# The MLP's weights loaded behind the first columns, b1 added by TensorE in graph 0, and new step orders

## What was changed

The four loads of the MLP's weights and biases move from ScalarE's queue to SyncE's, behind the eight column loads of graph 0. In graph 0, b1 is split into high and low parts, and TensorE adds it to each of the eight hidden tiles by two products with a constant 1/128; square and RMS scaling then read the PSUM bank, and four banks are used in place of three. The step lists of all engines are laid in a new order, in the head, the middle and the tail. The warm steps of the head name 31 products where they named 62; 21 of the 31 stand ahead of the first gather.

The order lists are cut here to their beginnings.

```diff
--- before.py
+++ after.py
@@ -22,17 +22,17 @@
 
 SP_HEAD = [
     "0 x 0, 0 x 1, 0 cols 0, 0 cols 1, 0 cols 2, 0 cols 3, 0 cols 4, 0 cols 5, 0 cols 6, 0 cols 7",
-    "0 weights, 0 rows 0, 0 mask, 1 x 0, 1 x 1, 1 cols 0, 1 cols 1, 0 rows 1, 0 rows 2, 0 rows 3",
-    "0 rows 4, 0 rows 5, 0 rows 6, 0 rows 7, 1 rows 0, 1 rows 1, 1 rows 2, 1 rows 3, 1 rows 4",
-    "1 rows 5, 1 cols 2, 1 cols 3, 2 x 0, 1 rows 6, 2 x 1, 1 cols 4, 1 cols 5, 1 rows 7, 1 cols 6",
-    "1 cols 7, 2 rows 0, 2 cols 0, 2 cols 1, 2 rows 1, 2 rows 2, 2 cols 2, 2 cols 3, 2 rows 3",
-    "2 cols 4, 2 rows 4, 2 cols 5, 0 store 0, 2 cols 6",
+    "0 mlpw, 0 weights, 0 rows 0, 1 x 0, 1 x 1, 0 rows 1, 0 rows 2, 0 rows 3, 0 rows 4, 0 rows 5",
+    "1 cols 0, 0 rows 6, 0 rows 7, 1 rows 0, 1 cols 1, 1 rows 1, 1 rows 2, 1 cols 2, 1 cols 3",
+    "1 rows 3, 2 x 0, 1 cols 4, 1 cols 5, 1 rows 4, 1 cols 6, 2 x 1, 1 cols 7, 1 rows 5, 1 rows 6",
+    "2 cols 0, 2 cols 1, 1 rows 7, 2 rows 0, 2 rows 1, 2 rows 2, 2 cols 2, 2 cols 3, 2 rows 3",
+    "0 mask, 2 cols 4, 2 cols 5, 0 store 0, 2 cols 6, 2 rows 4",
 ]
 
 SP_ORDER = [
-    "-1 store 1, 1 cols 7, 1 rows 5, 0 mask, 2 x 0, 2 x 1, 2 cols 0, 2 cols 1, 1 rows 6, 1 rows 7",
-    "2 rows 0, 2 rows 1, 2 rows 2, 2 cols 2, 2 cols 3, 2 rows 3, 2 cols 4, 2 rows 4, 2 cols 5",
-    "0 store 0, 2 cols 6",
+    "-1 store 1, 1 cols 7, 1 rows 5, 2 x 0, 1 rows 6, 2 x 1, 1 rows 7, 2 cols 0, 2 cols 1",
+    "2 rows 0, 0 mask, 2 rows 1, 2 rows 2, 2 cols 2, 2 cols 3, 2 cols 4, 2 rows 3, 0 store 0",
+    "2 cols 5, 2 rows 4, 2 cols 6",
 ]
...
 PE_HEAD = [
-    "0 eps 0, 0 warm 2, 0 gather 0 0 0, 0 warm 2, 0 gather 0 0 1, 0 eps 1, 0 gather 0 1 0",
-    "0 gather 0 1 1, 0 gather 0 0 2, 0 gather 0 1 2, 0 gather 0 0 3, 0 gather 0 1 3, 0 warm 2",
-    "0 mlp1 0, 0 mlp1 1, 0 mlp1 2, 0 mlp1 3, 0 mlp1 4, 0 mlp1 5, 0 mlp1 6, 0 mlp1 7, 0 fold 0",
-    "0 fold 1, 0 fold 2, 0 warm 6, 0 hidT 0, 0 warm 4, 0 fold 3, 0 hidT 1, 0 fold 4, 0 hidT 2",
-    "0 hidT 3, 0 mlp2 0, 0 warm 9, 0 hidT 4, 0 mlpT 0, 0 hidT 5, 0 mlp2 1, 0 warm 7, 0 hidT 6",
-    "0 mlpT 1, 0 hidT 7, 0 warm 1, 0 mlp2 2, 0 mlpT 2, 0 warm 3, 0 mlp2 3, 0 mlpT 3",
...
+    "0 warm 18, 0 eps 0, 0 warm 3, 0 gather 0 0 0, 0 gather 0 0 1, 0 eps 1, 0 gather 0 1 0",
+    "0 warm 1, 0 gather 0 0 2, 0 gather 0 1 1, 0 gather 0 0 3, 0 gather 0 1 2, 0 mlp1 0, 0 mlp1 1",
+    "0 mlp1 2, 0 mlp1 3, 0 gather 0 1 3, 0 warm 2, 0 mlp1 4, 0 mlp1 5, 0 mlp1 6, 0 mlp1 7",
+    "0 hidT 0, 0 hidT 1, 0 hidT 2, 0 hidT 3, 0 mlp2 0, 0 fold 0, 0 hidT 4, 0 mlpT 0, 0 hidT 5",
+    "0 mlp2 1, 0 fold 1, 0 fold 2, 0 fold 3, 0 hidT 6, 0 mlpT 1, 0 hidT 7, 0 fold 4, 0 mlp2 2",
+    "0 mlpT 2, 0 warm 1, 0 mlp2 3, 0 warm 1, 0 mlpT 3, 0 warm 1, 0 gather 1 0 0, 0 gather 1 1 0",
...
 ACT_HEAD = [
-    "0 norm 0 0, 0 input 0 0, 0 adj 0, 0 weights 0, 0 norm 0 1, 0 adj 1, 0 input 0 1, 0 norm 0 2",
-    "0 input 0 2, 0 adj 2, 0 norm 0 3, 0 input 0 3, 0 adj 3, 0 adj 4, 0 adj 5, 0 adj 6, 0 adj 7",
-    "0 weights 1, 0 gather 0 0, 0 gather 0 1, 0 square 0, 0 square 1, 0 square 2, 0 square 3",
-    "0 square 4, 0 square 5, 0 square 6, 0 sigmoid 0, 0 sigmoid 1, 0 weights 2, 0 weights 3",
-    "0 weights 4, 0 square 7, 0 sigmoid 2, 0 hidT 0, 0 sigmoid 3, 0 weights 5, 0 hidT 1",
...
+    "0 norm 0 0, 0 adj 0, 0 input 0 0, 0 norm 0 1, 0 adj 1, 0 input 0 1, 0 adj 2, 0 adj 3",
+    "0 norm 0 2, 0 adj 4, 0 input 0 2, 0 norm 0 3, 0 input 0 3, 0 adj 5, 0 adj 6, 0 adj 7",
+    "0 weights 0, 0 b1, 0 gather 0 0, 0 weights 1, 0 square 0, 0 square 1, 0 square 2, 0 square 3",
+    "0 gather 0 1, 0 sigmoid 0, 0 sigmoid 1, 0 square 4, 0 sigmoid 2, 0 square 5, 0 sigmoid 3",
+    "0 square 6, 0 square 7, 0 hidT 0, 0 hidT 1, 0 sigmoid 4, 0 sigmoid 5, 0 mlp2 0, 0 hidT 2",
...
 DVE_HEAD = [
-    "0 stats 0 0, 0 eps, 0 var 0 0, 0 stats 0 1, 0 var 0 1, 0 stats 0 2, 0 var 0 2, 0 stats 0 3",
-    "0 var 0 3, 0 input 0 0, 0 adj 0, 0 adj 1, 0 input 0 1, 0 weights 0, 0 adj 2, 0 input 0 2",
-    "0 input 0 3, 0 adj 3, 0 adj 4, 0 adj 5, 0 adj 6, 0 adj 7, 0 weights 1, 0 edge 0, 0 biases",
-    "0 gather 0 0, 1 stats 0 0, 0 gather 0 1, 0 mlp1 0, 0 mlp1 1, 0 mlp1 2, 0 mlp1 3, 0 mlp1 4",
-    "0 msq 0, 0 mlp1 5, 0 edge 1, 0 mlp1 6, 0 mlp1 7, 0 rms 0, 0 rms 1, 0 msq 1, 1 var 0 0",
-    "1 stats 0 1, 0 rms 2, 0 rms 3, 0 msq 2, 0 edge 2, 1 var 0 1, 0 weights 2, 0 hidT 0",
-    "0 weights 3, 0 weights 4, 0 weights 5, 0 hidT 1, 0 weights 6, 0 edge 3, 0 rms 4, 0 rms 5",
...
+    "0 stats 0 0, 0 var 0 0, 0 stats 0 1, 0 var 0 1, 0 stats 0 2, 0 eps, 0 var 0 2, 0 stats 0 3",
+    "0 adj 0, 0 var 0 3, 0 input 0 0, 0 adj 1, 0 input 0 1, 0 adj 2, 0 adj 3, 0 input 0 2",
+    "0 adj 4, 0 input 0 3, 0 adj 5, 0 adj 6, 0 adj 7, 0 weights 0, 0 b1, 0 gather 0 0",
+    "0 weights 1, 0 edge 0, 1 stats 0 0, 0 msq 0, 0 biases, 1 var 0 0, 0 rms 0, 0 rms 1, 0 msq 1",
+    "0 gather 0 1, 0 rms 2, 1 stats 0 1, 0 rms 3, 0 edge 1, 1 var 0 1, 0 msq 2, 0 hidT 0",
+    "0 hidT 1, 0 rms 4, 0 rms 5, 0 msq 3, 0 edge 2, 0 rms 6, 0 rms 7, 0 hidT 2, 0 hidT 3",
+    "0 weights 2, 0 mlpT 0, 0 stats 1 0, 0 var 1 0, 0 edge 3, 0 hidT 4, 0 weights 3, 0 hidT 5",
...
@@ -508,7 +506,9 @@
         ag_hi_done = sem("ag_hi_done", 6)
         ag_lo_done = sem("ag_lo_done", 6)
         hid_done = sem("hid_done", KT)
-        hid_biased = sem("hid_biased", KT)
+        b1_hi_done = sem("b1_hi_done", 0)
+        b1_ready = sem("b1_ready", 0)
+        hid_biased = sem("hid_biased", KT, 0)
         squared = sem("squared", KT)
         mseps_done = sem("mseps_done", KT // 2)
         rrms_done = sem("rrms_done", KT // 2)
@@ -559,8 +559,12 @@
             return (0, 0, None, 1, 0)[j] * parts(f, 1) + c + 1
 
 
+
+        b1_hi, b1_lo, share = h_hi[:, 0:H], h_lo[:, 0:H], h_hi[:, H:H + P]
+
+
         def mlp1_bank(f, t):
-            return bank[t % 3] if f == 0 else P_F[(2, 0, 2, 0, 2, 0, 0, 2)[t]]
+            return bank[(0, 1, 2, 5)[t % 4]] if f == 0 else P_F[(2, 0, 2, 0, 2, 0, 0, 2)[t]]
 
         def hidT_bank(f, t):
             return P_F[1 + t % 2] if f == 0 else P_F[1]
@@ -629,6 +633,14 @@
                 sp.wait_ge(out_done, nth(out_done, g, c + 1))
                 sp.dma_start(out[g, half(c), :].rearrange("(t p) d -> p t d", p=P),
                              xb[:, g % 3, tiles(c), :]).then_inc(out_stored, 16)
+
+            def load_mlp_weights(f):
+
+                sp.dma_start(raw[:, O_W1:O_W1 + H], t_in["W1"]).then_inc(mlp_w_in, 16)
+                sp.dma_start(raw[:, O_W2:O_W2 + HB * D].rearrange("p (b d) -> p b d", b=HB),
+                             t_in["W2"].rearrange("(b p) d -> p b d", p=P)).then_inc(mlp_w_in, 16)
+                for dst, name in ((b1_b, "b1"), (rms_b, "rms")):
+                    sp.dma_start(dst[:, :], t_in[name].partition_broadcast(P)).then_inc(mlp_b_in, 16)
 
             def load_weights(f):
 
@@ -649,7 +661,7 @@
                 load_w(raw[:, R_L:R_L + L * D].rearrange("p (l d) -> p l d", l=L),
                        t_in["WlT"].rearrange("l e d -> e l d"))
 
-            run(SP_HEAD, SP_ORDER, SP_TAIL, {"x": load_x, "weights": load_weights, "cols": load_cols, "rows": load_rows,
+            run(SP_HEAD, SP_ORDER, SP_TAIL, {"x": load_x, "mlpw": load_mlp_weights, "weights": load_weights, "cols": load_cols, "rows": load_rows,
                            "mask": load_mask, "store": store})
             sp.wait_ge(out_stored, nth(out_stored, B, 0))
 
@@ -708,16 +720,23 @@
                 if t == 0:
                     pe.wait_ge(w_lo_done, 1)
                     pe.wait_ge(h_new, nth(h_new, f - 1, 2))
+                if f == 0:
+                    pe.wait_ge(b1_ready, 2)
+                    if t >= 4:
+                        pe.wait_ge(hid_normed, t - 3)
+                    if t % 4 == 3:
+                        pe.wait_ge(ag_lo_done, 1)
+                    pe.matmul(mlp1_bank(f, t)[:, :], share, b1_hi, start=True, stop=False)
+                    pe.matmul(mlp1_bank(f, t)[:, :], share, b1_lo, start=False, stop=False)
                 pe.wait_ge(ag_lo_done, nth(ag_lo_done, f, 1 if t < TC else 2))
                 if f == 0:
-                    if t >= 3:
-                        pe.wait_ge(hid_biased, t - 2)
+                    pass
                 elif t == 7:
                     pe.wait_ge(mlp_biased, nth(mlp_biased, f, 1))
                 elif t >= 2:
                     pe.wait_ge(hid_biased, nth(hid_biased, f, (1, 2, 3, 4, 6)[t - 2]))
                 ns = slice(t * P, (t + 1) * P)
-                product(mlp1_bank(f, t)[:, :], (ag_hi[:, ns], ag_lo[:, ns]), w(O_W1, H), True, True
+                product(mlp1_bank(f, t)[:, :], (ag_hi[:, ns], ag_lo[:, ns]), w(O_W1, H), f > 0, True
                         ).then_inc(hid_done, 1)
 
             def hid_turn(f, t):
@@ -753,7 +772,7 @@
             def mlp_turn(f, v):
                 pe.wait_ge(mlp_biased, nth(mlp_biased, f, v + 1))
                 if f == 0:
-                    pe.wait_ge(ag_lo_done, 1)
+                    pe.wait_ge(hid_normed, KT)
                 else:
```

(52 more changed lines are left out.)

## The computation

```python
h = jnp.maximum(_layernorm(x, axis=-1), 0.0)          # before each layer
# layer 0: agg = epsilon * h + adj @ h
#          x += silu(rmsnorm(agg @ W1 + b1) * rms_weight) @ W2 + b2       (128 -> 512 -> 128)
# layer 1: y = layer_norm(h, gamma, beta)
#          x += h + relu((adj @ y) @ W_rel + b_rel + y @ W_root)
# layer 2: x += adj @ (h @ weight) + bias
# layer 3: five rounds of h = GRU(A.T @ (h @ weight[l]), h), A = (adj != 0);  x += h * mask
```

## Baseline

| | |
|---|---|
| median of three runs | 1198.52 us (1198.12 to 1201.11) |
| the profiled execution's own time | 1197.59 us |
| its span in the trace | 1195.8 us |
| TensorE busy | 1145.8 us, 96% |
| VectorE busy | 884.1 us, 74% |
| ScalarE busy | 687.2 us, 57% |
| GpSimd busy | 521.2 us, 44% |
| mean granted clock of TensorE | 0.997 |

### Its profile

One profiled execution on the slowest core, in us unless ns is written; L12 is line 12 of the kernel. 1 busy time (PEld: TensorE's weight loads), 2 busy tenths in 40 slices (PEclk: granted clock), 3 DMA queues, 4 the chain that ended last, 5 costly groups with the idle time before them and its releaser, 6 DMA issues.

```text
span 1195.8 us, 17382 instructions
## 1 busy us (share of the span) xinstructions
PE 1145.8 (96%) x5750; PEld 835.7 (70%) x5750; DVE 884.1 (74%) x2020; ACT 687.2 (57%) x1263; POOL 521.2 (44%) x522
## 2 busy tenths in 40 slices
PE   5788999999999999999999999999999999998997
PEld 4676677777777776786777777777767767676554
DVE  5978678598777887688785987778876868855545
ACT  5537564566647575475655766375754856544443
POOL 1633564345541475325652355424653146523332
PEclk9999999999999999999999999999999999999999
DMA  9235200171003500045000620026000430000000
GB/s 316 72 106 180 67 1 2 39 238 41 2 1 114 190 15 1 1 154 164 1 1 25 215 78 1 1 92 209 18 1 1 150 97 1 1 1 19 1 1 18
DMA packets 40056, 78.76 MB, mean 66 GB/s; under 512 B 4768, under 2 KB 23200, under 8 KB 39968
## 3 DMA queue, kind: packets, MB, share of 16 engines
q1 hardware_dynamic: 38864, 76.60, 19.7%
q10 hardware_dynamic: 1104, 1.05, 0.3%
HBM read 73.44 MB, written 4.19 MB: 65 GB/s over the span
## 4 chain that ended last, share of the span: by engine, by line
PE 85%; DVE 8%; ACT 3%; issue 2%; DMA 1%; POOL 0%; SPq 0%; DVEq 0%; ACTq 0%
PE bank L811 21%; PE bank L663 19%; PE bank L665 18%; PE bank L664 18%; PE bank L669 7%; DVE stats L1088 1%; PE bank L679 1%; DMA adj_rows<-in_adj_dram 1%; DVE gru_work L1225 1%; DMA adj_rows<-in_adjT_dram 1%; DVE edges L1130 1%; DVE gn_lo L1237 1%; DVE gru_work L1218 1%; ACT gru_work L1030 0%; DVE h L1232 0%
## 5 line engine op out<-in xcount | busy, mean ns | idle before, releaser
L1327 POOL TENSOR_TENSOR gru_work<-gru_work,h 128x512 f32<-128x512 f32 x80 | 104.6, 1308 | 371.3 <-ACT gru_work L1030 371.3
L811 PE MATMUL bank<-edges,gn_hi 128*128 128x512 fp8e4 x640 | 244.0, 381 | 3.9 <-DVE gn_lo L1237 3.8
L811 PE MATMUL bank<-edges,gn_lo 128*128 128x512 fp8e4 x640 | 242.8, 379 | 0.0
L663 PE MATMUL bank<-adjT_hi,fn_hi 128*128 128x512 f32 x384 | 157.4, 410 | 4.0 <-DVE adjT_lo L1136 1.6
L665 PE MATMUL bank<-adjT_lo,fn_hi 128*128 128x512 f32 x384 | 150.4, 392 | 0.0
L664 PE MATMUL bank<-adjT_hi,fn_lo 128*128 128x512 f32 x384 | 150.0, 391 | 0.0
L1300 POOL TENSOR_TENSOR rstd<-vareps,neghalf 128x4 f32<-128x4 f32 (+1 forms) x90 | 96.9, 1077 | 110.8 <-DVE vareps L1098 109.6
L811 PEld LDWEIGHTS bank<-edges,gn_hi 128*128 128x128 f16 x640 | 62.5, 98 | 89.0 <-issue 27.7
L1335 POOL TENSOR_TENSOR h_lo<-h,h_hi 128x512 fp32r<-128x512 f32 x80 | 113.7, 1421 | 6.7
L663 PE MATMUL bank<-h_hi,w_hi 128*128 128x512 f32 x240 | 104.2, 434 | 5.3 <-DVE gn_lo L1237 3.4
L811 PEld LDWEIGHTS bank<-edges,gn_lo 128*128 128x128 f16 x640 | 62.9, 98 | 61.5 <-issue 0.3
(11 more groups left out here) (130 smaller groups left out, 2699.5 us busy)
## 6 DMA issues: line engine op xcount, KB each, us to landing
adj_rows<-in_adj_dram SPq DMA_DIRECT2D x64, 512.0 KB, 3.6
adj_cols<-in_adjT_dram SPq DMA_DIRECT2D x58, 512.0 KB, 3.7
xb<-in_x_dram SPq DMA_DIRECT2D x16, 256.0 KB, 5.1
out_dram<-xb SPq DMA_DIRECT2D x16, 256.0 KB, 3.0
hid<-in_adjT_dram SPq DMA_DIRECT2D x2, 512.0 KB, 11.2
gru_work<-in_W_dram ACTq DMA_DIRECT2D x2, 256.0 KB, 6.3
adj_rows<-in_adjT_dram SPq DMA_DIRECT2D x1, 512.0 KB, 8.1
sig_or_convT<-in_adjT_dram SPq DMA_DIRECT2D x1, 512.0 KB, 12.1
```

The lines of the kernel that those rows point to most:

```text
L663: pe.matmul(ps, wh, mh, start=start, stop=False)
L811: last = pe.matmul(P_S[c][:, :], piece[:, m, :], edges[:, g % 2, m, half(c)], start=(m == 0 and piece is gn_hi), stop=(m == KT - 1 and pie ...
L1327: pool.tensor_tensor(z_t[:, c, :], z_t[:, c, :], h[:, half(c)], ALU.mult).then_inc(old_part_done, 1)
```

## Timing with the edit

Faster: a run takes 0.86% less time than it did.

The changed kernel takes 1188.70 us (median of four runs, 1187.00 to 1189.97) against 1198.37 us for the kernel before, run beside it. The ratio is 0.9914, with a 95% interval of 0.9901 to 0.9927, so about 10.3 us are gained. Times and ratios here are those of executions in the chip's fast state; one execution, of the run with the loads alone, took 6622.74 us and is left out. The profiled execution took 1189.97 us and has a span of 1188.2 us; that of before had 1195.8 us.

The account below looks back on a forecast made before the run. The prediction took TensorE to set the time, busy 911.4 of 920 us between 180 and 1100 us, with gains only where it idles, mostly at the start. Sum: 1198.5 - 5.5 - 6 + 1.5 - 1.5 = 1187 us, range 1178 to 1195.

Parts of the forecast that it names:

- The two main mechanisms, loads and VectorE: Head: adjacency columns arrive about 3.3 us sooner; VectorE loses eight b1 additions, about 5.3 us.
- The first stage: First 30 us, bound by loads: earlier columns and no ScalarE weight split ahead of node parts, 5 to 6 us gained together.
- The second stage: 30 to 60 us, VectorE binds: eight b1 additions gone, part of the edge casts later, 5 to 7 us gained.
- the two preparing steps: VectorE, 30 to 60 us: an added subtraction and a small fill, about 0.7 us together.
- the casts moved behind the stage: VectorE, 30 to 60 us: part of eight edge casts, 0.79 us each, put later; no separate gain given.
- TensorE's sixteen products: Head: new products that add b1, at most 6.3 us, reckoned 4 us, much in gaps; 1.5 us charged.
- The middle: 180 to 1100 us: new orders win at most the 8.6 us of TensorE idle, more likely 1 or 2 us.
- the tail unchanged: End of the kernel: its dependent steps stay, so no gain was counted there.
- The rival: New middle order brings 3 us waits in five rounds, head gives back half its gain: about 1206 us; slower given 0.07.

## Afterwards

### Why the prediction was right

The forecast was 1187 us in 1178 to 1195; 1188.70 us was measured, 9.7 us faster by the medians and 10.3 us by the ratio. The two main mechanisms, loads and VectorE, held; that the sum came within 2 us is in part luck, since its terms were off in both directions, as told below.

**The main cause.** In graph 0's hidden layer VectorE binds, and the change takes work from it. When eight additions of 128x512 were put back as work alone, 5.5 us together, their result unread and TensorE still adding b1, the second gather started 5.3 us later and the kernel took 1196.42 us, 6.8 us more by the ratio. Executions of the two kernels at an equal mean clock differ by 3.2 to 7.1 us, so some 5 us, by estimate, are the work itself and the rest goes with a lower clock. The other cause is the loads: with the MLP's weights put back ahead of the columns the kernel lost 3.7 us (1193.42 us), and on the kernel before the moved loads alone gained 2 to 3 us (1196.70 us). 6.8 and 3.7 make 10.5 us, beside the 10.3 measured; but the two were measured one at a time, and with b1 back on VectorE all of the gain goes although the loads stay moved, so that they simply add is not shown.

**The first stage, forecast 5 to 6 us by loads and ScalarE's order.** The mechanism of the loads was right: 1.05 MB ahead of the columns at 315 GB/s were reckoned as 3.3 us, and ScalarE's last column split starts at 17.95 us, with the loads put back at 21.33 and in the kernel before at 20.99, so 3.0 to 3.4 us sooner. The first split there waits for its column. The other 2 us or so were to come from ScalarE, which no longer splits weights ahead of the node parts; no run shows them. The first hidden product came 5.9 us sooner, of which 3.3 us go away with the loads put back. But the forecast took the lead there as if it stayed: the first half of the hidden layer now starts ahead of the last quarter of the gather, and the last hidden tile leads by 0.2 us alone. What the loads are worth in the time is 2 to 4 us; the term was too large. With the loads put back TensorE also had the half clock behind the wait for its first product, to 17.3 us, so that not all of the 3.7 us need be the columns.

**The second stage, forecast 5 to 7 us by VectorE.** Right. VectorE was read as the bound from 30 to 60 us, since it was busy 28.2 of 30 us, and it was: 5.5 us of additions move the second gather by 5.3 us. In the time they cost 6.8 us, some 5 of them at an equal clock, against the 5.3 that were reckoned; the two preparing steps last 0.90 us where 0.7 was reckoned. What the casts moved behind the stage are worth was not measured.

**TensorE's sixteen products, forecast 4 us of which 1.5 would show.** The sixteen products, at the 0.23 us by which they follow one another, come to 3.7 us. The last hidden product is no later than before for all that. But TensorE works nearly without a gap from 14.7 to 35.9 us, so they take most of the lead that the first hidden product had. No run takes them out without putting work on VectorE, and whether 1.5 us was the right charge stays open.

**The middle, forecast 1 to 2 us gained.** Not shown. The lead went down from 8.8 us at graph 1's start to 7.6 at the end in the profiled pair. With before's middle and tail lists under the new head the kernel took 1191.11 us, which can't be told from the changed kernel by its interval, and the lead shrank by as much. From graph 1's start to graph 7's the profiled execution of before took 842.0 us and those of the other kernels, with either lists, 843.5 to 846.1; why stays open. Only the last stretch, from graph 7's start on, is shorter in every trace with the new lists, by 0.3 to 1.2 us, where the forecast saw the tail unchanged.

**What the forecast did not see: the clock.** After its first products the kernel before had the full clock through the head. The changed one has 0.92 from 30 to 60 us and 0.91 from 60 to 90: TensorE, with 31 filler products fewer in the head, goes to the lower of its two levels (1.2 in place of 2.4 GHz), though it idles no more in these 60 us than before (10.8 us against 10.9). Ahead of the first fall it had waited 0.56 and 1.28 us. The second gather's first products then follow at 0.42 us instead of 0.23, 1.7 us lost, and the third gather, behind a wait of 2.03 us, loses 1.6 us in the same way. Two executions with a mean clock of 0.996 and 0.997 took 1187.0 and 1187.5 us, two with 0.993 and 0.994 took 1190.0 and 1189.9: some 2.7 us go with it. Putting back the 31 dropped filler products did not win them (1189.66 us): in its trace the second gather starts 1.1 us later, graph 1 0.65 us sooner, and the end comes 0.3 us sooner.

**Where the rival stood.** The rival was that new waits in the middle would make the kernel slower. The middle had 7.7 us of idle in 920 after, 8.6 before. No such waits came. The rival's 1206 us does not follow from its own terms: five waits of 3 us and half of the head's 10 us make 1198.5 + 15 - 5 = 1208.5. The ends of the forecast's range, 1178 and 1195, were not worked out from any term.

**What was found and not sized apart.** With b1 really back on VectorE, and the squares and the scaling reading SBUF, all of the gain went, in two layouts of the steps (1200.56 and 1200.82 us). That is some 11 us, against 6.8 for the additions as work. In the first layout the clock goes a long way to explain it: its executions at a mean clock of 0.993 took 1196.6 and 1197.5 us, some 7 us more than the changed kernel at 0.993, and those at 0.984 to 0.986 took 1201.5 to 1202.6. In the second layout, filler against the half clock gave 1.8 us back (1198.95 us). Three of that layout's scalings, which read SBUF and run under GpSimd's products (1.76, 1.16 and 1.76 us), together last 2.5 us longer than at 0.74 us each. The kernel before paid nothing of the kind: its eight scalings, from SBUF too, last 0.74 and 0.75 us in the mean. The remainder may be the longer path of a tile or the steps as laid by hand; which of them was not separated. The Trainium skill's page "SBUF — State Buffer", section "Who interferes with whom", has a rule for this: a VectorE instruction with two SBUF inputs contends with a GpSimd instruction that reads SBUF, and one with at most one SBUF input does not, unless it runs in a mode that takes both ports. The traces agree: 1.76 and 1.16 us with the tile in SBUF, 0.74 and 0.73 us with it in PSUM, all four under GpSimd's SiLU products.

### What to carry to other kernels

In a stretch where VectorE binds, a bias over the free axis can be added by TensorE into the accumulating bank, at 0.46 us of products a tile, and the next steps can read the bank: here that saved VectorE eight additions of 0.69 us, and the scaling from the bank did not lengthen under GpSimd's products. Judge it by the whole kernel's time, since TensorE pays for it. Load first what the first stage reads, and only then the weights of the second. When the price of some work is measured by putting it back, compare executions of an equal clock too: here the kernel with the added work was also granted less. When filler products are cut because idle time shrank, look at the granted clock of that stretch afterwards, and time the kernel with the filler before putting it back.

### What the runs showed of the hardware that was not expected

A VectorE instruction on two elements per partition took 1.25 us under GpSimd's products, and 0.16 us a few us later without them (the mean-square step, 35.70 and 39.78 us in the changed kernel's trace). Not every short step is held up so: one on four elements per partition at 35.63 us, also under GpSimd's products, took 0.15 us. So a short VectorE step under GpSimd's long ones may not be short.

The same head gave different second gathers and different clocks: 58.26 us in the changed kernel, where the clock was 0.92 from 30 to 60 us, and 60.34 us with the middle lists of before, whose head has the same steps but one of VectorE's, where it was 0.89.
